# Two alternative attention paths change places in each engine's program

**Trace summary.** One profiled execution on the slowest core, in us unless ns is written; L12 is line 12 of the kernel. 1 busy time (PEld: TensorE's weight loads), 2 busy tenths in 40 slices (PEclk: granted clock), 3 DMA queues, 4 the chain that ended last, 5 costly groups with the idle time before them and its releaser, 6 DMA issues. The chain is left out here.

```text
span 2116.2 us, 30354 instructions
## 1 busy us (share of the span) xinstructions
PE 1929.1 (91%) x10299; PEld 824.6 (39%) x10427; DVE 1726.8 (82%) x2529; ACT 1436.8 (68%) x1953; POOL 942.0 (45%) x825
## 2 busy tenths in 40 slices
PE   7889999989999989999989999889999978999997
PEld 4442222222221222222222222366666544777775
DVE  6779999999999999999999999757888874443443
ACT  5768999988999988999989999646554521111111
POOL 4764454443334333444433344335665563434434
PEclk9999999999999999999999999999999988999999
DMA  6552120222212021215330010111000104444441
GB/s 211 197 176 46 26 37 17 33 49 46 33 23 33 1 59 35 33 23 153 105 99 14 13 36 23 47 41 39 31 31 11 50 31 135 118 116 101 117 112 25
DMA packets 119040, 133.74 MB, mean 63 GB/s; under 512 B 33498, under 2 KB 109107, under 8 KB 118193
## 3 DMA queue, kind: packets, MB, share of 16 engines
q1 hardware_dynamic: 104304, 117.86, 20.5%
q0 software_dynamic: 14592, 14.08, 3.7%
HBM read 96.85 MB, written 50.63 MB: 70 GB/s over the span
## 5 line engine op out<-in xcount | busy, mean ns | idle before, releaser
L2467 DVE SCALAR_TENSOR_TENSOR arena<-ps,arena 128x1024 f32<-128x1024 f32 (+1 forms) x1071 | 1147.1, 1138 | 42.9 <-ACT arena L2428 34.7
L2428 ACT ACTIVATE arena<-ps 128x1024 f32<-128x1024 f32 (+1 forms) x1194 | 1041.4, 935 | 111.0 <-PE ps L2362 97.7
L2362 PE MATMUL ps<-arena 128*128 128x512 bf16 (+3 forms) x2176 | 581.4, 365 | 104.8 <-DVE arena L2467 78.2
L2378 PE MATMUL ps<-arena,values 128*32 128x512 f32 (+3 forms) x4608 | 565.7, 568 | 7.7 <-ACT arena L2415 4.3
L2484 POOL TENSOR_SCALAR arena<-arena 128x512 f32<-128x512 f32 x123 | 236.1, 1920 | 499.2 <-ACT arena L2433 499.1
L2362 PEld LDWEIGHTS ps<-arena 128*128 128x128 bf16 x2304 | 155.0, 97 | 696.0 <-DVE arena L2467 533.0
L2193 POOL DMA_INDIRECT out<-values,slot_ids x80 | 124.1, 1551 | 213.4 <-DVE values L2063 187.2
L2378 PEld LDWEIGHTS ps<-arena,values 128*32 128x32 f32 x4608 | 94.0, 108 | 231.2 <-issue 185.9
L1763 ACT ACTIVATE arena<-ps 128x320 f32<-128x320 f32 x64 | 28.1, 438 | 227.5 <-PE ps L1573 227.5
L2502 POOL TENSOR_SCALAR_AFFINE_SELECT arena<-arena 128x512 f32<-128x512 f32 (+3 forms) x148 | 81.0, 573 | 211.1 <-DVE arena L2467 211.0
L2487 POOL TENSOR_TENSOR arena<-arena 128x512 f32<-128x512 f32 x123 | 157.1, 1277 | 10.3
(11 more groups left out here) (218 smaller groups left out, 1917.0 us busy)
## 6 DMA issues: line engine op xcount, KB each, us to landing
arena<-parts_dram SPq DMA_DIRECT2D x320, 64.0 KB, 2.3
parts_dram<-arena SPq DMA_DIRECT2D x32, 384.0 KB, 2.9
arena<-parts_dram SPq DMA_DIRECT2D x24, 512.0 KB, 7.2
arena<-in_gate_and_up SPq DMA_DIRECT2D x16, 704.0 KB, 4.2
slots_in_dram<-in_empty_slots SPq DMA_DIRECT2D x10, 1040.0 KB, 25.4
arena<-slots_in_dram SPq DMA_DIRECT2D x16, 650.0 KB, 4.8
arena<-in_L_attn_x SPq DMA_DIRECT2D x8, 512.0 KB, 4.1
arena<-in_rope SPq DMA_DIRECT2D x8, 512.0 KB, 4.5
```

The source lines that it names most:

```text
L2362: last = pe.matmul(ps_s[:, unit.bank + i, p.at:p.at + p.width], m.k_stack[:, group.g % 2 * HG + p.head, p.kt * P:p.kt * P + P], q_stack[:, ...
L2378: last = pe.matmul(ps_o[32 * p.head:32 * p.head + 32, p.w0:p.w0 + p.width], m.values_flat[:, at:at + 32], probs[:, job.at % PROB_BANKS, p. ...
L2428: act.activation(probs[:, unit.slot:unit.slot + n], ps_s[:, unit.bank:unit.bank + n], ACT.Exp, scale=1.0 / DH ** 0.5).then_inc(exped, 1)
L2467: dve.scalar_tensor_tensor(p, ps_s[:, unit.bank:unit.bank + n], 0.0, p, ALU.not_equal, ALU.mult).then_inc(bank, 1)
```

**Starting point.**

- median of 3 runs: 2118.44 us (2116.19 to 2118.55)
- profiled execution: 2118.2 us
- its span: 2116.2 us
- TensorE busy: 1929.1 us (91%)
- VectorE busy: 1726.8 us (82%)
- ScalarE busy: 1436.8 us (68%)
- GpSimd busy: 942.0 us (45%)

**Reference program.**

```python
scores = jnp.einsum('bhsd,bhtd->bhst', q, k) / math.sqrt(float(DH))
mask = jnp.tril(jnp.ones((S, S), dtype=scores.dtype))
scores = scores * mask
scores = jnp.where(scores == 0.0, -jnp.inf, scores)
attn = jax.nn.softmax(scores, axis=-1)
out = jnp.einsum('bhst,bhtd->bhsd', attn, v)
...
return out @ wo.T
```

**Patch.** In each of the five engines' programs the conditional block of the general path, `If(flag < 1)`, moves ahead of the block of the bounded path, `If(flag > 0)`. What is in the blocks stays the same. TensorE's part; the other four are alike:

```diff
@@ -2388,6 +2388,8 @@
             flag = bounded(pe)
+            with pe.If(flag < 1):
+                other[1](pe)
             with pe.If(flag > 0):
                 for unit in plan.units:
...
                     for group in plan.weighed_after[unit.n]:
                         weigh(group)
-            with pe.If(flag < 1):
-                other[1](pe)
             tokens[1](pe)
```

More of the change, by code:

```diff
@@ L2297, in _ @@
             flag = bounded(sp)
+            with sp.If(flag < 1):
+                other[0](sp)
             with sp.If(flag > 0):
@@ L2323, in _ @@
                 store(BLOCKS - 1)
-            with sp.If(flag < 1):
-                other[0](sp)
             tokens[0](sp)
@@ L2417, in _ @@
             flag = bounded(act)
+            with act.If(flag < 1):
+                other[2](act)
             with act.If(flag > 0):
@@ L2436, in _ @@
                 open_norm(m, act)
-            with act.If(flag < 1):
-                other[2](act)
             tokens[2](act)
@@ L2457, in _ @@
             flag = bounded(dve)
+            with dve.If(flag < 1):
+                other[3](dve)
             with dve.If(flag > 0):
@@ L2471, in _ @@
                 dve.sem_inc(m.divided, 1)
-            with dve.If(flag < 1):
-                other[3](dve)
             tokens[3](dve)
@@ L2478, in _ @@
             flag = bounded(pool)
+            with pool.If(flag < 1):
+                other[4](pool)
             with pool.If(flag > 0):
@@ L2504, in _ @@
                 open_deviation(m, pool)
-            with pool.If(flag < 1):
-                other[4](pool)
             tokens[4](pool)
```

**Estimate beforehand.** Attention was taken as bound by its pipeline of scores, exponentials, masks and weighing, which the change leaves alone; +4.7 us at its start less 2.1 at its end gave +2.6 us, so 2121.0 us, range 2118.0 to 2124.0.

**After the run.** About level: a run takes 0.25% more time than it did.

The change made the kernel slower: 2123.19 us (median of 20 runs) against 2117.65 us before (median of 20), a ratio of 1.0025 with a 95% interval of 1.0017 to 1.0033, that is 3.6 to 7.0 us. The profiled execution's span is 2120.3 us, 4.1 us longer than before.

The account below looks back on a forecast made before the run.

Parts of the forecast that it names:

- A jump that was half hidden at the end becomes fully visible at the start: Attention's start: all engines wait for the flag, so the whole jump, 4.2 to 5.4 us, say 4.7, is added.
- Only about 2.1 us come back at the end: Attention's end: TensorE still needs ScalarE's normalised block, so its start moves only from 1359.52 to about 1357.4.
- Attention's body is left alone: Inside attention: the change leaves the pipeline of scores, exponentials, masks and weighing alone and acts only at attention's two ends.
- The sum of 2.6 us: Whole kernel: +4.7 us at attention's start less 2.1 us at its end, about 0.12% slower.
- the forecast range: Whole kernel's time: 2118.0 to 2124.0 us around 2121.0; faster by over 0.2% 5%, within 0.2% 75%, slower 20%.
- The way named for a clear loss: Both ends: TensorE's start jump costs 6.0 us and a later wait takes back the end's gain, giving 2124.4 us.

**Why the prediction was partly right.**

The kernel became 5.5 us slower (2117.65 to 2123.19 us, 0.17% to 0.33%). **The main cause is the jump over the general path, a long stretch of code that isn't executed, which now stands at attention's start, where every engine waits for the flag and nothing hides it:** from the flag's cast to TensorE's first score product it takes 5.8 us instead of 2.7. The gain at the other end did not pay for it, since TensorE's clock took that back; attention's body also grew, by 1.0 and 2.9 us in the two traces of the changed kernel.

- *A jump that was half hidden at the end becomes fully visible at the start: right, and its size was set too high.* Forecast were 4.7 us; the two traces of the changed kernel show 3.1, and one with transposes added at attention's end 3.7. With TensorE's paths exchanged alone it was 3.4 us, and the kernel took 2121.95 us. With the general path cut to one instruction it was 0.2 us, and the kernel took 2116.65 us. The size was read from holes at the end, 4.2 us on VectorE and 5.4 us on TensorE. Why the jump is shorter at the start is not shown: without any jump TensorE still stood at the end for 3.4 us, waiting for ScalarE, but in the kernel before ScalarE's block was ready 2.2 us before TensorE went on, so that wait does not account for the 5.4 us. The Trainium skill, Runtime: NRT & Kernel Launch, section Instruction fetch mechanics, says that a taken branch to code outside what is already fetched holds the engine for a fetch. The long and the short path (3.1 and 0.2 us) agree, though no row shows the fetch itself.
- *Only about 2.1 us come back at the end: right for the wait, wrong for the time.* The wait shrank by 1.98 us, from 6.00 to 4.02 us. But the step took TensorE's work behind the hole to be as long as before. It was not: TensorE still stands idle for 3.4 us, the granted clock falls to 1.2 GHz as the work comes, and the 16 products that ran 3.72 us took 6.21 (5.68 in a second trace). From attention's last transposes to the group of products behind those 16 it is 14.2 us before and 14.8 (14.3) us after, so nothing came back. How much the clock takes varies: with TensorE's paths exchanged alone the same pause was followed by 5.28 us for the 16 products and 13.4 us in all, so 0.8 us did come back. Two runs show that it is the clock: with 24 transposes that nobody reads in the hole the changed kernel fell from 2123.57 (its median in that comparison) to 2118.64 us, and the kernel without a general path, which at 2117.13 us gained nothing, fell to 2113.32 us.
- *Attention's body is left alone: wrong by 1.0 to 2.9 us.* It grew by 0.98 us (2.9 in the second trace), by 1.3 with the transposes added, by 0.7 with TensorE's paths exchanged alone, and by less than 0.2 where the general path was left out or short. One piece comes back each time: the issues of one load of queries took 4.6 to 4.9 us in all four traces with TensorE's long jump at the start, and 3.6 in the other four; in the changed kernel's first trace TensorE waited 0.47 us for that load. What slows these issues is open.
- *The sum of 2.6 us, most likely (75%) inside 0.2%.* It was 5.5 us, 0.25%, with an interval that begins at 0.17%. The start, attention's first products, its body and its end add 3.1 + 0.4 + 1.0 + 0.6 = 5.1 us in the changed kernel's first trace and 3.1 + 0.0 + 2.9 + 0.1 = 6.0 us (from unrounded figures) in its second, both within the interval of 3.6 to 7.0 us. The time lies in the forecast range, near its upper end, in part by luck: 1.6 us too much at the start stood against 2.2 to 2.7 us too little at the end and the growth of the body. The way named for a clear loss (the end's gain taken back) is what happened at the end, by the clock and not by a wait; its other half, a jump of 6.0 us, did not come.

**What to carry to other kernels.**

Code that isn't executed has a place, and jumping over much of it cost 3 us or more: put the jump where its engine waits anyway, or keep the path that isn't taken short. Before counting a shorter hole as gain, look at TensorE's granted clock on both sides of it and at the products behind it, as a hole that remains can slow the work behind it by more than was gained. Where TensorE must wait and work follows, some transposes that nobody reads can be worth more than the hole's 3.4 us (3.8 us here without the general path, 4.9 in the changed kernel, without a line of real work changed).

**What the runs showed of the hardware.**

A shorter pause of TensorE at attention's end was mostly no cheaper than a longer one. After 5.4 us without work, in the kernel before, the granted clock had been down for 3 us when the work came, and was back for the 16 products behind two groups of transposes. After 3.4 us, in the changed kernel, it fell as the work came and stayed down over most of them (0.50 and 0.65 in the stretches where the kernel before had 1.00). From attention's last transposes to the group of products behind those 16 it took 14.2 us with the long pause, and 13.4, 14.3, 14.6, 14.7 and 14.8 us in five traces with the short one. 24 transposes, 2.78 us in all, in that pause kept the clock at 2.4 GHz, and it took 11.2 us.

The jump's price at attention's start did not rise with the number of engines that jump together (3.4 us for TensorE alone, 3.1 to 3.7 for all five). At attention's end VectorE's was 4.0 us with all five jumping there (idle 4.18 with the jump, 0.16 without), and 3.2 us in the one trace where TensorE's jump stood at the start instead (idle 3.40).
